# One-core graph attention layer with layer norm: gathers issued in step with the tiles, first variance operation on VectorE, TensorE taking 2 and 1 of 5 edges by turns, setup reordered

## What was changed

- GpSimd issues 40 gathers before its loop over the steps, in place of 72. In the loop it issues one a step up to step 11, then nine in ten steps, never further ahead than before.
- `var_e` (variance / 256 + eps) is computed on VectorE one step after `var_n`; GpSimd keeps only the power.
- TensorE takes 2 edges of even loads and 1 of odd ones; VectorE takes the other 3 or 4. The final addition of the constant becomes four operations.
- The count of the window's rows (`below`, `row_i`) and the sum of the biases stand earlier in VectorE's program, and one load's edge terms stand before its wait for `rows_i`.
- The table windows of `c_table` are issued as soon as the first window has landed, with the loads of `x` behind them instead of two ahead.
- Small shifts: the gathers of `cwin` and `cw` stand 2 and 4 places earlier, and 17 spans are scored before the main part.

```diff
--- before.py
+++ after.py
...
@@ -77,7 +76,7 @@
 START = [sum(BATCHES[:k]) for k in range(NB + 1)]
 BMAX = max(BATCHES)
 EVEN = slice(5, 11)
-AHEAD, SCORED_BEFORE = 26, 16
+AHEAD, SCORED_BEFORE = 26, 17
 
 RG = 72
 RA = 640
@@ -101,13 +100,18 @@
 NM = (NT + MT - 1) // MT
 HOT_SLOT, COUNT_SLOT, MASKED_SLOT, EDGES_SLOT, SPREAD_SLOT, HAS_SLOT = 1, 3, 5, 6, 8, 10
 
-WT_AT, DWIN_AT, DWIN_BACK_AT, TURN_AT, SRC_AT, PARTS_AT = 6, 10, 24, 8, 9, 13
-CHECK_AT, SCORES_AT, FLAG_AT, WEIGHTS_AT, ZERO_FIRST = 18, 22, 21, 2, 4
-CWIN_AT, CW_AT = 30, 38
+WT_AT, DWIN_AT, DWIN_BACK_AT, TURN_AT, SRC_AT, PARTS_AT = 6, 10, 24, 8, 9, 11
+CHECK_AT, SCORES_AT, FLAG_AT, WEIGHTS_AT, ZERO_FIRST = 18, 21, 20, 2, 4
+CWIN_AT, CW_AT, GATHERED_BEFORE = 28, 34, 40
 
 assert START[NB] == NS and TB * TR >= NS and (E - P) % STEP == 0 and MT * HT == MS * HS <= P
 assert TB * TR == NM * MS
 assert RG % 4 == 0 and NECH * ECH == EC and RA % SPAN == 0 and RA % P == 0
+
+
+def by_pe(c):
+
+    return 2 - c % 2
 
 
 def need(t):
@@ -151,7 +155,10 @@
 
 def gathered_to(t):
 
-    return min(NS, max(need(t), 0) + RG)
+    if t < 0:
+        return GATHERED_BEFORE
+    early = min(t + 1, VAR + 4)
+    return min(NS, max(need(t), 0) + RG, GATHERED_BEFORE + early + 9 * (t + 1 - early) // 10)
 
 
 
...
@@ -592,12 +599,11 @@
                 for rows, at in group_parts(x, q):
                     sp.dma_start(at, rows).then_inc(s_xin[q % XSLOTS], 16)
 
-            sp.wait_ge(s_cready, 3)
+            sp.wait_ge(s_ctab0, 16)
             load(0)
-            load(1)
-            sp.wait_ge(s_cstore, 32)
             for rows, part in windows_of(c_lin[:, :], (WFIRST, WMAIN, WROWS)):
                 sp.dma_start(c_table[rows, :], part).then_inc(s_ctab, 16)
+            load(1)
             load(2)
             load(3)
             sp.wait_ge(s_cw, 16 * TB)
@@ -718,7 +724,7 @@
                     G[:, g % RG, :], None, x, bass.IndirectOffsetOnAxis(ap=srcidx[:, g:g + 1], axis=0),
                     bounds_check=N - 1, oob_is_err=False).then_inc(s_gather[g // 4 % (RG // 4)], 16)
 
-            for g in range(RG):
+            for g in range(GATHERED_BEFORE):
                 if g == CWIN_AT:
                     pool.wait_ge(s_ctab0, 16)
                     pool.indirect_dma_start(
@@ -736,15 +742,12 @@
 
             with pool.If(windows_fit(pool)):
                 for t in range(LAST_STEP):
-                    for g in range(gathered_to(t - 1) if t else RG, gathered_to(t)):
+                    for g in range(gathered_to(t - 1), gathered_to(t)):
                         gather(g)
                     if t in ROOT_AT:
                         v = ROOT_AT.index(t)
                         first, n = VGROUPS[v]
                         group = slice(first, first + n)
-                        pool.wait_ge(s_var, v + 1)
-                        pool.tensor_scalar(var_e[:, group], var_n[:, group], 1.0 / D, EPS, ALU.mult, ALU.add)\
-                            .then_inc(s_var_e, 1)
                         pool.wait_ge(s_var_e, v + 1)
                         pool.tensor_tensor(rstd[:, group], var_e[:, group], power[:, 0:n], ALU.pow)\
                             .then_inc(s_rstd, 1)
...
@@ -844,7 +848,7 @@
             act.wait_ge(s_cready, 1)
             act.dma_start(c_lin[:, EC * P:E].rearrange("a (p e) -> p (a e)", e=1), c_rest[:, 1:2],
                           allow_slow_non_contiguous=True).then_inc(s_cstore, 16)
-            act.wait_ge(s_cready, 3)
+            act.wait_ge(s_cready, 5)
             act.dma_start(c_lin[:, 0:EC * P].rearrange("a (p e) -> p (a e)", e=EC), c_out[:, :])\
                 .then_inc(s_cstore, 16)
             act.wait_ge(s_cstore, 32)
@@ -934,14 +938,14 @@
                         pe.wait_ge(s_ea[c % ERING], 16 * (c // ERING + 1))
                         if c >= 2:
                             pe.wait_ge(s_turned, c - 1)
-                        for e in range(EPE):
+                        for e in range(by_pe(c)):
                             mm = pe.transpose(turning[c % 2][:, e * P:(e + 1) * P],
                                               edges_in(c)[:, e, :], ident[:, :])
                         mm.then_inc(s_turn, 1)
                     if c >= 1:
                         pe.wait_ge(s_turned, c)
-                        for e in range(EPE):
-                            at = (c - 1) * EPE + e
+                        for e in range(by_pe(c - 1)):
+                            at = (c - 1) * 2 + e
                             mm = pe.matmul(pe_terms[:, at:at + 1],
                                            turned_edges(c - 1)[:, e * P:(e + 1) * P], v_col[:, :],
                                            start=True, stop=True)
...
@@ -1109,7 +1113,7 @@
 
                 for c in loads:
                     dve.wait_ge(s_ea[c % ERING], 16 * (c // ERING + 1))
-                    for e in range(EPE, ECH):
+                    for e in range(by_pe(c), ECH):
                         part = edges_in(c)[:, e, :]
                         ins = dve.tensor_tensor_reduce(
                             out=part, in0=part, in1=v_bc[:, :], scale=1.0, scalar=0.0, op0=ALU.mult,
@@ -1140,11 +1144,6 @@
             dve.wait_ge(s_first, 16)
             dve.tensor_copy(firsts[:, :], firsts_i[:, :]).then_inc(s_attn, 1)
 
-            dve.wait_ge(s_vload, 32)
-            for c in range(KC):
-                dve.tensor_scalar(attn_rep[:, c, :], ones_bf[:, :], attn_c[:, c:c + 1], None, ALU.mult)\
-                    .then_inc(s_attn, 1)
-
             dve.wait_ge(s_pe0, 1)
             for k in range(TB):
                 ins = dve.tensor_scalar(below[0:TR, k, 0:FIRST_ROWS], R[1][0:TR, 0:FIRST_ROWS],
@@ -1153,11 +1152,18 @@
             link(ins)
             link(dve.tensor_scalar(row_f[0:TR, :], nrows[0:TR, :], -1.0, 0.0, ALU.add, ALU.max))
             dve.tensor_copy(row_i[0:TR, :], row_f[0:TR, :]).then_inc(s_rowidx, 1)
+            dve.wait_ge(s_vload, 32)
+            for c in range(KC):
+                dve.tensor_scalar(attn_rep[:, c, :], ones_bf[:, :], attn_c[:, c:c + 1], None, ALU.mult)\
+                    .then_inc(s_attn, 1)
             dve.wait_ge(s_pe0, 3)
             dve.tensor_copy(v_bc[:, :], A[0][:, 0:KE]).then_inc(s_v, 1)
             dve.tensor_copy(v_col[:, :], A[0][:, KE:KE + 1]).then_inc(s_v, 1)
             dve.wait_ge(s_v, 1)
 
+            dve.wait_ge(s_wload, 64)
+            dve.tensor_tensor(bne[:, :], bn_c[:, :], be_c[:, :], ALU.add).then_inc(s_attn, 1)
+            edge_terms(range(0, 1))
             dve.wait_ge(s_rows, 16 * TB)
             link(dve.tensor_copy(rows_f[0:TR, :, :], rows_i[0:TR, :, :]))
             for k in range(TB):
@@ -1174,9 +1180,7 @@
             link(dve.tensor_copy(start_sf[0:TR, :], start_s[0:TR, :]))
             link(dve.tensor_scalar(win_f[0:TR, :], start_sf[0:TR, :], float(WROWS - 1), None, ALU.min))
             dve.tensor_copy(win_i[0:TR, :], win_f[0:TR, :]).then_inc(s_winidx, 1)
-            dve.wait_ge(s_wload, 64)
-            dve.tensor_tensor(bne[:, :], bn_c[:, :], be_c[:, :], ALU.add).then_inc(s_attn, 1)
-            edge_terms(range(0, TURN_AT))
+            edge_terms(range(1, TURN_AT))
 
             dve.wait_ge(s_win, 16 * TB)
             for k in range(TB):
@@ -1266,11 +1270,16 @@
             by_load = c_out[:, :].rearrange("p (c e) -> p c e", e=ECH)
             main = c_main[:, :].rearrange("p (c e) -> p c e", e=ECH)
             dve.wait_ge(s_ttr, NECH)
-            dve.tensor_scalar(by_load[:, :, EPE:ECH], main[:, :, EPE:ECH], const_c[:, 0:1], None, ALU.add)\
+            dve.tensor_scalar(by_load[:, :, 2:ECH], main[:, :, 2:ECH], const_c[:, 0:1], None, ALU.add)\
+                .then_inc(s_cready, 1)
+            dve.tensor_scalar(by_load[:, 1::2, 1:2], main[:, 1::2, 1:2], const_c[:, 0:1], None, ALU.add)\
                 .then_inc(s_cready, 1)
             dve.wait_ge(s_edot, NECH)
-            dve.tensor_scalar(by_load[:, :, 0:EPE], pe_terms.rearrange("p (c e) -> p c e", e=EPE),
-                              const_c[:, 0:1], None, ALU.add).then_inc(s_cready, 1)
+            terms = pe_terms.rearrange("p (c e) -> p c e", e=2)
+            dve.tensor_scalar(by_load[:, :, 0:1], terms[:, :, 0:1], const_c[:, 0:1], None, ALU.add)\
+                .then_inc(s_cready, 1)
+            dve.tensor_scalar(by_load[:, 0::2, 1:2], terms[:, 0::2, 1:2], const_c[:, 0:1], None, ALU.add)\
+                .then_inc(s_cready, 1)
             scores(range(NECH - 2 - SCORES_AT, SCORED_BEFORE))
 
             def backward(part):
@@ -1423,6 +1432,12 @@
                 dve.tensor_tensor(var_n[:, t:t + n], square[:, t:t + n], sums[:, t:t + n, 1], ALU.add)\
                     .then_inc(s_var, 1)
 
+            def group_base(v):
+                t, n = VGROUPS[v]
+                dve.wait_ge(s_var, v + 1)
+                dve.tensor_scalar(var_e[:, t:t + n], var_n[:, t:t + n], 1.0 / D, EPS, ALU.mult, ALU.add)\
+                    .then_inc(s_var_e, 1)
+
             def group_offset(v):
```

(14 more changed lines are left out.)

## What the kernel has to compute

```python
def _layernorm(x, axis=-1, eps=1e-05):
    m = jnp.mean(x, axis=axis, keepdims=True)
    v = jnp.var(x, axis=axis, keepdims=True)
    return (x - m) / jnp.sqrt(v + eps)

# x: 50000 x 256; src, dst: 25000 edges, dst sorted; edge_attr: 25000 x 128; Wn: 256 x 256; We: 256 x 128
def _L0_gnn_ref(x, edge_index, edge_attr, Wn, bn, We, be, attn):
    ...
    h = x @ Wn.T + bn
    e = edge_attr @ We.T + be
    xj = h[src].reshape(-1, H, C)
    ee = e.reshape(-1, H, C)
    a = jax.nn.leaky_relu(jnp.sum((xj + ee) * attn, axis=-1), NEG_SLOPE)
    m = jax.ops.segment_max(a, dst, num_segments=N)
    a = jnp.exp(a - m[dst])
    denom = jax.ops.segment_sum(a, dst, num_segments=N)
    a = a / (denom[dst] + 1e-16)
    msg = (xj * a[..., None]).reshape(-1, H * C)
    out = jax.ops.segment_sum(msg, dst, num_segments=N)
    return jax.nn.relu(out)

x = _layernorm(x + _L0_gnn_ref(x, edge_index, edge_attr_128, ...), axis=-1)
```

## Baseline

| | before |
|---|---|
| time, median of 3 runs | 716.74 us (716.57 to 717.06) |
| time of the profiled execution | 715.88 us |
| its span | 714.1 us |
| mean granted TensorE clock | 0.964 |
| busy PE / DVE / ACT / POOL | 84% / 84% / 72% / 63% |
| chain that ended last | DVE 36%, PE 30%, POOL 15%, issue 10%, DMA 5%, ACT 2% |

### One profiled run, no edit

One profiled execution on the slowest core, in us unless ns is written; L12 is line 12 of the kernel. 1 busy time (PEld: TensorE's weight loads), 2 busy tenths in 40 slices (PEclk: granted clock), 3 DMA queues, 4 the chain that ended last, 5 costly groups with the idle time before them and its releaser, 6 DMA issues.

```text
span 714.1 us, 12565 instructions
## 1 busy us (share of the span) xinstructions
PE 597.5 (84%) x3162; PEld 531.0 (74%) x3162; DVE 602.1 (84%) x2592; ACT 517.1 (72%) x1166; POOL 447.3 (63%) x444
## 2 busy tenths in 40 slices
PE   2699339105989899899999999999999999999993
PEld 2599239104879798787987887888888888899993
DVE  1598259205999999999999999999999999999983
ACT  3552014104789698788988997998898889899997
POOL 3157367778768787677886887788787772122112
PEclk9999999756999999999999999999999999999998
DMA  9976746222678687676887787777777786567565
GB/s 269 345 255 218 153 137 191 64 64 83 192 216 242 191 250 235 181 220 194 262 255 218 221 242 220 235 236 239 221 240 220 225 249 204 182 202 212 178 197 168
DMA packets 137268, 148.64 MB, mean 208 GB/s; under 512 B 13929, under 2 KB 125696, under 8 KB 137195
## 3 DMA queue, kind: packets, MB, share of 16 engines
q1 hardware_dynamic: 117070, 119.09, 53.1%
q0 software_dynamic: 15536, 26.45, 13.8%
q10 hardware_dynamic: 4588, 2.28, 1.2%
HBM read 111.51 MB, written 56.41 MB: 235 GB/s over the span
## 4 chain that ended last, share of the span: by engine, by line
DVE 36%; PE 30%; POOL 15%; issue 10%; DMA 5%; ACT 2%; ACTq 0%; POOLq 0%; SPq 0%; DVEq 0%
PE R L1032 16%; POOL G L717 12%; PE A L1022 8%; DVE X L1394 8%; DVE junk L1127 7%; DVE stats L1400 7%; DVE M L1352 6%; PE R L945 3%; POOL rstd L749 2%; DMA ds_table<-in_src 2%; ACT X L881 1%; DMA c_lin<-c_out 1%; PE pC L938 1%; PE A L938 1%; DMA rows_i<-in_dst,row_i 1%
## 5 line engine op out<-in xcount | busy, mean ns | idle before, releaser
L1032 PE MATMUL R<-WT,AT 128*128 128x256 f32 x1564 | 410.1, 389 | 45.7 <-ACT AT L865 44.5
L717 POOL DMA_INDIRECT G<-in_x,srcidx x313 | 331.9, 1060 | 104.2 <-issue 84.2
L1032 PEld LDWEIGHTS R<-WT,AT 128*128 128x128 f32 x1564 | 275.9, 192 | 86.9 <-ACT AT L865 60.3
L881 ACT ACTIVATE X<-X,nmr,rstd 128x256 f32<-128x256 f32 x391 | 228.0, 587 | 39.7 <-DVE nmr L1429 39.4
L874 ACT ACTIVATE R<-bn_all,has_col 128x256 f32<-128x256 f32 x391 | 186.9, 478 | 62.1 <-DVE X L1394 57.6
L1022 PE MATMUL A<-M,G 128*128 128x160 f32 x1252 | 224.0, 302 | 0.7 <-DVE M L1352 0.7
L1022 PEld LDWEIGHTS A<-M,G 128*128 128x128 f32 x1252 | 206.6, 193 | 17.0 <-DVE M L1352 0.8
L1394 DVE SCALAR_TENSOR_TENSOR X<-R,X 128x256 f32<-128x256 f32 x391 | 160.2, 410 | 10.3 <-PE R L1032 10.1
L1400 DVE BATCH_NORM_STATS2 stats<-X 128x6 f32<-128x256 f32 x391 | 161.3, 413 | 0.0
L865 ACT COPY AT<-A 128x320 f32<-128x320 f32 x313 | 128.5, 411 | 24.5 <-PE A L1022 18.9
L1127 DVE CUSTOM_DVE_ANT_0 junk<-G,u_bc 128x256 bf16<-128x256 f32 x313 | 127.7, 412 | 0.9 <-DMA G<-in_x,srcidx 0.9
(11 more groups left out here) (147 smaller groups left out, 313.1 us busy)
## 6 DMA issues: line engine op xcount, KB each, us to landing
X<-in_x SPq DMA_DIRECT2D x97, 512.0 KB, 5.3
out<-X SPq DMA_DIRECT2D x97, 512.0 KB, 3.5
X<-in_edge_attr SPq DMA_DIRECT2D x21, 320.0 KB, 7.1
ea_own<-in_edge_attr SPq DMA_DIRECT2D x18, 320.0 KB, 5.9
G<-in_x,srcidx POOLq DMA_INDIRECT x313, 3.4
ds_table<-in_dst ACTq DMA_DIRECT2D x1, 1552.0 KB
ds_table<-in_src SPq DMA_DIRECT2D x1, 1552.0 KB
c_table<-c_lin SPq DMA_DIRECT2D x1, 1296.0 KB
```

Of the source, the lines that this page charges most:

```text
L717: pool.indirect_dma_start(G[:, g % RG, :], None, x, bass.IndirectOffsetOnAxis(ap=srcidx[:, g:g + 1], axis=0), bounds_check=N - 1, oob_is_e ...
L881: act.activation(tile, tile, ACT.Identity, bias=nmr[:, t:t + 1], scale=rstd[:, t:t + 1])\
L1032: mm = pe.matmul(projected(t), AT[:, c, at:at + P], WT[:, c, :], start=False, stop=(c == KC - 1), skip_group_check=True)
```

## On the chip

Run time went down by 3.7%.

| | before | after |
|---|---|---|
| time, median | 716.90 us (716.57 to 718.26) | 689.92 us (689.5 to 693.32) |
| ratio | | 0.9631, 95% interval 0.9597 to 0.9664 |
| span of the profiled execution | 714.1 us | 688.4 us |
| mean granted TensorE clock | 0.964 | 0.980 |
| busy PE / DVE / ACT / POOL | 84% / 84% / 72% / 63% | 87% / 89% / 75% / 63% |

The change made the kernel faster by 3.7%, 27.0 us, where 38.7 us had been forecast. The ratio makes 690.3 us of the earlier 716.74, just past the upper end of the range.

A forecast was written before the change was run, and what follows sets the result against it. The prediction took VectorE's 39.7 us stop behind late GpSimd as the larger place, with VectorE nearly always busy in the middle. 716.7 - 37.5 - 2 - 1.3 - 4 + 4 + 3 = 678.9, taken as 678 us, range 668 to 690.

The forecast's parts named there:

- The first stop: Before the first `rstd`: 30 fewer GpSimd gathers of 1.30 us shrink VectorE's 39.7 us wait to 2 us, minus 37.5 us.
- The clock: TensorE's granted clock was 0.50 until about 175 us, after the stop; minus 2 us.
- Setup: Before the main part: twenty edges moved to VectorE, minus 1.3 us; stores without loads of `x` beside them, minus 4 us.
- The extra VectorE operation: In the long middle, busy VectorE gets 50 small operations of some 0.155 us, partly overlapped; plus 4 us.
- GpSimd without slack: In the middle, 7.2 gathers and a root take 11.5 us against 11.4 us of 8 tiles; delays reach VectorE, plus 3 us.
- The strongest rival of the prediction: Each later group of 8 tiles waits 0.9 us for GpSimd, 49 times, 44 us, giving 723 us; slower had chance 0.02.

## Looking back

### Why the prediction was too hopeful

The kernel took 27.0 us less, where 38.7 had been forecast. The main cause of the gain is that VectorE's stop of 39.7 us before the first `rstd` (the inverse roots that GpSimd makes for each group of 8 tiles) is gone, since GpSimd has 30 gathers fewer to issue in front of it. The gain falls short because the new schedule of the gathers brings later roots and gathered rows late in the middle: 16.8 us, where 3 had been put for the schedule. Below, the lead is how much earlier than in the kernel before VectorE takes up the `rstd` of the same group (it makes `nmr` from it); the groups are counted from 0.

**The first stop, right.** The forecast counted the transfers in GpSimd's program order: 30 fewer gathers of 1.30 us before the first root, and a wait of 2 us left of 39.7. VectorE's wait for the first `rstd` is 1.55 us; with 72 gathers put back and the rest of the change kept it is 39.9 us again. The schedule of the gathers alone takes the kernel from 715.75 to 694.64 us, all the rest of the change alone to 709.28 us.

**The clock, wrong.** Minus 2 us was taken for the end of the time that TensorE spent at a granted clock of 0.50 after the stop. Its first group of 8 tiles after the stop took 12.49 us before (168.30 to 180.79, mean granted clock 0.74) and takes 12.70 us now (122.16 to 134.86, 0.88). With the old setup, the same VectorE program and only the gathers rescheduled it took 12.25 us at 1.00, so the half clock cost 0.24 us at most. 0.50 is 1.2 GHz, the lower of the two levels, and VectorE was busy throughout (5.00 of the 5 us from 170 to 175). TensorE: Matmul & The Clock Gate, a page of the Trainium skill, says under What's actually happening that the array's clock is 1.2 GHz in its idle state. The trace agrees from 140 to 165 us, with 0.50 and no work on TensorE; from 80 to 95 us, where TensorE had no work either, it shows 1.00.

**Setup, right in kind, too small.** Forecast were 1.3 us from moving 20 edges to VectorE and 4 us from the stores without the loads of `x` beside them. (It is 19 edges: one of each odd load.) The `cwin` gather is 9.15 us earlier: the store starts 3.9 us sooner and takes 6.52 us instead of 8.37, and the first window 3.04 instead of 6.44. VectorE's part of the edges was forecast to end near 74.3; its first addition behind them stands at 71.36, only 1.05 us later than before, and the wait of 5.1 us for TensorE's part is gone. In the four runs with the new setup the store and the window take 5.97 to 6.52 and 3.00 to 3.18 us, in the run that kept the old one 8.14 and 5.29 us. That it is the loads of `x`, and not another part of the reordering, wasn't tried alone. The sum of the gains came out near the forecast (46.1 us at the first use of `rstd`, for 44.8) partly by luck: 2 us that never came stand against a setup worth more than was put for it.

**The extra VectorE operation, right in size, wrong in what it costs.** Plus 4 us was forecast for 50 operations of some 0.155 us. They last 0.149 us (median). With the gathers scheduled as before, VectorE had 2.7 us more work from group 12 to 48, and 3.3 us more between the two kernels with the new schedule: 0.07 to 0.09 us for each of 36 operations. But GpSimd was spared an operation of 0.37 us in front of each root. With the gathers scheduled as before, VectorE's waits for `rstd` and for TensorE's `R` fell by 2.9 us in the same groups, and no lead was lost there. That kernel lost 2.2 us in all, up to group 12; the kernel with the schedule of the gathers alone, which has no such operation on VectorE, lost 2.1 us there too. Perfetto Trace Analysis, a page of the Trainium skill, says under Optimizing Scalar/DVE Operations that VectorE is busy for some 60 ns of overhead per instruction on SBUF, with the profiled latency about twice that as its latter half overlaps with the next instruction. The trace agrees roughly, with 0.149 us of latency and 0.07 to 0.09 us of work.

**GpSimd without slack: the step that failed.** The prediction compared two means, 7.2 gathers and a root in 11.5 us against 11.4 us for 8 tiles, and put plus 3 us for the delays that reach VectorE. They cost 10.3 us. Neither side keeps to its mean. Gathers come in whole numbers: 8 of them and a root kept GpSimd for 12.67 us without a wait for another engine, 7 for some 10.9. A group of 8 tiles took between 9.9 and 15.5 us in the kernel before while gathers were being issued, as softmax work falls into some and not into others. Where 8 gathers meet a short group, the root is late, and VectorE waits for it (8 waits, 11.1 us in all, in groups 16 to 36); the lead falls there, and twice in the group behind too. Roots 1, 6 and 11 have 8 gathers in front of them as well, but their groups took 12.2 to 12.6 us in the kernel before, and VectorE didn't wait. Where a group is long, GpSimd waits for VectorE instead (19.5 us in 10 waits from root 12 to root 36), and the lead stays as it was. The strongest rival of the prediction, a wait of 0.9 us in each of 49 groups, is this same effect; it came in few groups only. With 6 or 7 gathers a group after step 160, the four places where 8 gathers had cost 8.1 us cost 1.3 us, and the kernel took 681.46 us. That the bursts count, and not the mean, is argued from where the waits stand: that kernel lowers both.

**A cost that was not in the sum.** VectorE waits 4.1 and 2.1 us, until 275 and 292 us, for gathered rows, and the lead falls by 6.5 us there. The scores of the next batch take rows faster between steps 86 and 110 (32 spans in 24 steps) than they are gathered (9 in 10 steps): by the two schedules in the source the distance shrinks from 15 spans to 4 at step 112. The gathers of 8 steps are issued only once the root in front of them has been taken, and a gather there took some 5.2 us from issue to landing, so that a distance of 4 is not enough: the last row that the first wait was for had been asked for 2.05 us before VectorE came. With 44 gathers ahead in place of 40 these waits were gone, though the landings took 5.0 us still, and the kernel took 684.59 us. The prediction had no term for gathered rows; comparing the two schedules step by step would have given it one.

**The sum.** Forecast: minus 44.8, plus 7. Measured at VectorE's first use of a `rstd`: minus 46.1, and then plus 20.5 in the middle, of which 10.3 are late roots, 6.5 late gathered rows and 2.3 in the first 12 groups. Some 1.3 are spread over other groups. The causes of the last two weren't traced.

### What to carry to other kernels

Taking work out of an engine that is late removes the stop that is seen, but the schedule that replaces it has to be compared with its consumers at every step, in whole numbers: the longest burst in front of each result against the shortest stretch of the consumer, and the smallest distance between what is fetched and what is read. A queue whose mean work is as long as its consumer's, here 11.5 us for 11.4, lost time in short stretches and got none back in the long ones. A start mark per group, compared between two kernels, shows where a lead is won and where it is given back. And work added to a busy engine has to be set against what it spares the engine it was taken from: here the added operation cost nothing net once the roots came sooner for it.

### What was not expected of the hardware

- The half clock cost next to nothing: with TensorE at 0.52 of its clock, VectorE still had no idle time from 170 to 175 us, and the group of 8 tiles took 12.49 us, against 12.25 at 1.00.
- A gather holds GpSimd for its issue, whatever else goes on: 1.00 us in the stop, with DMA at a share of 0.23, and 1.06 us in the middle, at 0.75, each with 0.30 us before it. DMA: Bandwidth & Descriptors, a page of the Trainium skill, says under SWDGE vs HWDGE vs iDMA that a core of GpSimd computes the descriptors in software; the trace fits that, as load on the DMA engines hardly changes the duration. (Both figures are of the kernel before.)
- A chain of small transfers in setup took much longer with the old order of the loads: a store of 97.5 KB took 8.14 and 8.37 us in two runs with it and 5.97 to 6.52 us in four with the new one, and the window of 256 KB behind it 5.29 and 6.44 us against 3.00 to 3.18 us. That the loads beside them are the cause wasn't tried alone.
